# A gated feed-forward stage cut into five full blocks and a remainder pair, and a recurrence stage with its silu calls, small weight loads and first stores in another order

## The diff under test

Gated stage: the hidden features are cut into five blocks of 128 and a remainder of 42. The remainder's value and gate columns are put side by side in a padded weight tile (columns 0 to 41 and 64 to 105), so that one pair of matmuls makes both; its products are laid on partitions 0 to 41 and 64 to 105, and its share of `down` is four matmuls of 42 rows at partitions 0 and 64 in turn. The remainder is computed first; `down` begins with it and takes the last full block last; `prepare` is split into `moments` and `normalise`, a block apart, and GpSimd's addition of b2 waits for the normalisation. Recurrence: the silu of z is done in two halves, each behind two silu calls of u under the same table; 19 small weight DMAs go out on SyncE's queue instead of ScalarE's; the zero rows are stored later; the first chunk's first delta rows are stored ahead of the second chunk's normalised rows.

```diff
-            def silu_u(f, half):
...
+            def silus(c, half):
+                f = c + 1
+                if f < NC:
+                    for q in (2 * half, 2 * half + 1):
...
+                        act.activation(u_at(f, q)[:], p_f[(q + 2) % 3][:], ACT.Silu, bias=cb[:, q:q + 1]).then_inc(s_u, 1)
+                if c >= 0:
+                    z = sz[c % 2][:, 2 * half:2 * half + 2]
+                    act.wait_ge(s_zr, 4 * c + 4)
+                    act.activation(z, z, ACT.Silu).then_inc(s_sz, 1)
                 if f > 0 or half > 0:
                     act.preload_act_table_set("natural_log_exp_and_others")
-            def silu_z(c):
...
             def front(c, n):
-                if n == 2 and c >= 0:
-                    silu_z(c)
+                if n in (3, 5) and c >= -1:
+                    silus(c, (n - 3) // 2)
...
-                dve.wait_ge(s_sz, c + 1)
+                dve.wait_ge(s_sz, 2 * c + q // 2 + 1)
...
             load_x(0)
...
+            for dst, nm in ((cb, "L0_attn_conv_b"), (dtb, "L0_attn_dt_proj_b"), (dpar, "L0_attn_D_param")):
+                for q in range(Q):
+                    sp.dma_start(dst[:, q:q + 1], A[nm].unsqueeze(1)[q * P:(q + 1) * P, :]).then_inc(s_w, 16)
...
+            sp.dma_start(w_out[:], A["L0_attn_out_proj_w"].rearrange("(q p) n -> p q n", p=P)).then_inc(s_w, 16)
+            store_xn(0)
+            load_x(1)
             for k in range(NS - 1):
                 for b in range(B):
                     sp.dma_start(rows(k, tile_slot(b * WPB), 1, -1), zrow[0:1, :]).then_inc(s_zeros, 16)
-            store_xn(0)
-            load_x(1)
             spread_bc(0)
-            store_xn(1)
             store_delta(0, 0)
             spread_delta(0, 0)
+            store_xn(1)
```

```diff
+FB, REST = HID // P, HID % P
+RG = 64
...
+            sp.wait_ge(s_pad, 1)
+            for f in range(DH):
+                for at, col in ((0, HID + FB * P), (RG, FB * P)):
+                    sp.dma_start(w1r[:, f, at:at + REST],
+                                 A["L0_ffn_w1"][l, f * P:(f + 1) * P, col:col + REST]).then_inc(s_w1l, 16)
             for f in range(DH):
                 sp.dma_start(w1[:, f], A["L0_ffn_w1"][l, f * P:(f + 1) * P, :]).then_inc(s_w1l, 16)
...
+            def up_rest(c):
+                if c == 0:
+                    pe.wait_ge(s_w1l, 16 * 3 * DH)
+                else:
+                    pe.wait_ge(s_hid, (FB + 1) * c - 1)
+                pe.wait_ge(s_hT, c + 1)
+                k = (FB + 1) * c % 2
+                for f in range(DH):
+                    ins = pe.matmul(p_a[k][0:RG + REST, :], w1r[:, f, :], hT[:, f, :], start=(f == 0), stop=(f == DH - 1))
+                ins.then_inc(s_w1, 1)
             def down(c):
...
-                pe.wait_ge(s_hid, NJ * (c + 1))
+                pe.wait_ge(s_hid, (FB + 1) * c + 1)
+                for q in range(2):
+                    for at, j0 in ((0, q), (RG, 2 + q)):
+                        pe.matmul(p_y[:, j0 * D:(j0 + 1) * D], hidr[at:at + REST, q * P:(q + 1) * P], w2r[at:at + REST, :],
+                                  start=(q == 0), stop=False, skip_group_check=True)
+                pe.wait_ge(s_hid, (FB + 1) * c + FB)
                 for half in range(2):
+                    for js in (range(FB - 1), range(FB - 1, FB)):
+                        if half == 0 and js[0] > 0:
+                            pe.wait_ge(s_hid, (FB + 1) * (c + 1))
+                        for j0 in (2 * half, 2 * half + 1):
+                            for j in js:
+                                ins = pe.matmul(p_y[:, j0 * D:(j0 + 1) * D], hid[:, j, j0 * P:(j0 + 1) * P], w2[:, j, :],
+                                                start=False, stop=(j == FB - 1), skip_group_check=True)
                     ins.then_inc(s_w2, 1)
...
+            def gate_rest(c):
...
+                for q, at in enumerate((0, RG)):
+                    cols = slice(q * CH // 2, (q + 1) * CH // 2)
+                    ins = dve.scalar_tensor_tensor(out=hidr[at:at + REST, :], in0=p_a[k][RG:RG + REST, cols],
+                                                   scalar=b1[0:REST, 0, FB:FB + 1], in1=gg[k][0:REST, cols], op0=ALU.add,
+                                                   op1=ALU.mult)
+                ins.then_inc(s_hid, 1)
...
+            dve.memset(w1r[:], 0.0).then_inc(s_pad, 1)
...
             for c in range(NC):
-                for j in range(3):
-                    gate(c, j)
+                gate_rest(c)
+                gate(c, 0)
                 if c + 1 < NC:
-                    prepare(c + 1)
-                for j in range(3, NJ):
+                    moments(c + 1)
+                gate(c, 1)
+                if c + 1 < NC:
+                    normalise(c + 1)
+                for j in range(2, FB):
                     gate(c, j)
                 if c + 1 < NC:
                     turn(c + 1)
...
         def _(pool):
             for c in range(NC):
                 if c + 1 < NC:
                     rsqrt(c + 1)
+                    pool.wait_ge(s_norm, c + 2)
```

More of the change, by code:

```diff
@@ L366, in in_z @@
                 act.activation(sz[f % 2][:, q], p_f[(q + 1) % 3][:], ACT.Copy).then_inc(s_zr, 1)
-            def silu_u(f, half):
[L369 to L375, removed]
+            def silus(c, half):
+                f = c + 1
+                if f < NC:
+                    for q in (2 * half, 2 * half + 1):
+                        old = f * Q + q - 6
+                        if old >= 0:
+                            act.wait_ge(s_ac, old * NG + 1)
+                            act.wait_ge(s_du, old + 1)
+                        act.wait_ge(s_cv, 4 * f + q + 1)
+                        act.activation(u_at(f, q)[:], p_f[(q + 2) % 3][:], ACT.Silu, bias=cb[:, q:q + 1]).then_inc(s_u, 1)
[3 more added lines that the diff above has]
+                    act.activation(z, z, ACT.Silu).then_inc(s_sz, 1)
                 if f > 0 or half > 0:
                     act.preload_act_table_set("natural_log_exp_and_others")
-            def silu_z(c):
-                act.wait_ge(s_zr, 4 * c + 4)
-                act.activation(sz[c % 2][:], sz[c % 2][:], ACT.Silu).then_inc(s_sz, 1)
-                act.preload_act_table_set("natural_log_exp_and_others")
             def x_proj(f):
@@ L424, in front @@
                     in_x(f, 2 * n + 1)
-                elif n in (3, 5):
-                    silu_u(f, (n - 3) // 2)
                 elif n == 6:
@@ L467, in decay @@
                                    scale=am[:, q, j, g:g + 1]).then_inc(s_ex, 1)
[L469 to L477, removed]
             for n in range(STEPS):
@@ L694, in _ @@
             sp.dma_start(cw[:], A["L0_attn_conv_w"].rearrange("(q p) n -> p q n", p=P)).then_inc(s_cw, 16)
+            for dst, nm in ((cb, "L0_attn_conv_b"), (dtb, "L0_attn_dt_proj_b"), (dpar, "L0_attn_D_param")):
+                for q in range(Q):
+                    sp.dma_start(dst[:, q:q + 1], A[nm].unsqueeze(1)[q * P:(q + 1) * P, :]).then_inc(s_w, 16)
+            sp.dma_start(w_xp[:], A["L0_attn_x_proj_w"].rearrange("(q p) n -> p q n", p=P)).then_inc(s_w, 16)
+            sp.dma_start(w_dt[:], A["L0_attn_dt_proj_w"]).then_inc(s_w, 16)
+            for a in range(4):
+                sp.dma_start(am[32 * a:32 * a + 32].rearrange("p q j g -> p (q j) g"),
+                              A["L0_attn_A_log"][:, 4 * a:4 * a + 4].rearrange("(r p) g -> p r g", p=32)).then_inc(s_w, 16)
+            sp.dma_start(w_out[:], A["L0_attn_out_proj_w"].rearrange("(q p) n -> p q n", p=P)).then_inc(s_w, 16)
+            store_xn(0)
+            load_x(1)
             for k in range(NS - 1):
@@ L1153, in gated @@
     w1 = sb("w1", [P, DH, 2 * HID])
-    w2 = sb("w2", [BJ, NJ, D])
-    b1 = sb("b1", [BJ, 2, NJ])
+    w1r = sb("w1r", [P, DH, RG + REST])
+    w2 = sb("w2", [P, FB, D])
+    w2r = sb("w2r", [RG + REST, D])
+    b1 = sb("b1", [P, 2, FB + 1])
     b2 = sb("b2", [P, D])
@@ L1161, in gated @@
     st, mv, rstd = sb("gst", [P, CT, 6]), sb("gmv", [P, CT, 2]), sb("grstd", [P, CT])
-    gg = [sb(f"gg{k}", [BJ, CH]) for k in range(2)]
-    hid = sb("ghid", [BJ, NJ, CH])
+    gg = [sb(f"gg{k}", [P, CH]) for k in range(2)]
+    hid = sb("ghid", [P, FB, CH])
+    hidr = sb("ghidr", [RG + REST, CH // 2])
     p_tr = ps("p_tr", DH * CH)
@@ L1166, in gated @@
     p_y = ps("p_y", CT * D)
+    s_pad = sem("g_pad")
     s_w1l, s_w2l, s_b1l, s_ln, s_b2l = (sem("g_" + n) for n in ("w1_loads", "w2_loads", "b1_loads", "ln_loads", "b2_load"))
@@ L1187, in _ @@
             load_h(1)
-            for j in range(NJ):
-                n = BLK[j]
-                sp.dma_start(w2[0:n, j, :], A["L0_ffn_w2"][l, j * BJ:j * BJ + n, :]).then_inc(s_w2l, 16)
+            for at in (0, RG):
+                sp.dma_start(w2r[at:at + REST, :], A["L0_ffn_w2"][l, FB * P:HID, :]).then_inc(s_w2l, 16)
+            sp.dma_start(w2[:], A["L0_ffn_w2"][l, 0:FB * P, :].rearrange("(j p) d -> p j d", p=P)).then_inc(s_w2l, 16)
```

(76 more changed lines are left out.)

## The program it belongs to

```python
# gated feed-forward, HID = 682, both layers; 8192 rows of 256
h = shift_token(x)
h = (h - mu) / sqrt(var + 1e-05) * lg + lb
a, g = split(h @ w1 + b1, 2)        # 2 x 682 columns
x = x + (a * gelu(g)) @ w2 + b2
# recurrence
x, z = split(layernorm(hidden) @ in_proj_w.T, 2)
u = silu(causal_conv(x) + conv_b)
dt, B_ssm, C_ssm = split(u @ x_proj_w.T)
delta = softplus(dt @ dt_proj_w.T + dt_proj_b)
h_t = exp(delta_t * A) * h_{t-1} + delta_t * u_t * B_t
y_t = sum_n h_t * C_t
out = ((y + u * D_param) * silu(z)) @ out_proj_w.T
```

## The kernel as it stood

| | us |
|---|---|
| median of 3 runs | 6307.5 |
| lowest, highest | 6300.15, 6309.89 |
| profiled execution | 6312.57 |
| its span | 6310.7 |
| TensorE busy in the span | 5316.9 (84%) |
| VectorE busy in the span | 4383.3 (69%) |
| ScalarE busy in the span | 2837.8 (45%) |
| GpSimd busy in the span | 3317.5 (53%) |
| first gated stage, 2965.7 to 3555: TensorE, VectorE, ScalarE busy | 535.42, 195.68, 67.23 |
| second gated stage, 4640 to 5220: TensorE, VectorE, ScalarE busy | 527.38, 191.18, 68.52 |
| recurrence, 300 to 500: VectorE, GpSimd, TensorE, ScalarE busy | 193.02, 179.94, 142.64, 140.77 |

### One profiled run, no edit

How to read it: one execution, slowest core, us unless ns; L and a number is a source line. 1 busy time by engine, 2 the same in 40 slices (tenths; PEclk the granted TensorE clock), 3 DMA queues, 4 the chain that set the end, 5 groups by cost and what they waited for, 6 DMA issues and landing times. The chain is left out here.

```text
span 6310.7 us, 79281 instructions
## 1 busy us (share of the span) xinstructions
PE 5316.9 (84%) x26028; PEld 3098.1 (49%) x26028; DVE 4383.3 (69%) x8780; ACT 2837.8 (45%) x6006; POOL 3317.5 (53%) x1922
## 2 busy tenths in 40 slices
PE   6777777777758999998999899999979998996877
PEld 2222222222215666665555466666645555554755
DVE  4999999999996777776333377777743336662348
ACT  5777766767744555554111255555521112331233
POOL 5989989899874444442001244444410005775424
PEclk8888888878869999999999999999999999998988
DMA  5455555455521111111111111111111115443855
GB/s 125 121 119 136 127 128 127 116 135 129 126 70 58 47 43 47 40 46 53 40 50 41 45 34 34 33 33 35 33 53 41 50 34 188 133 135 102 220 170 189
DMA packets 501132, 549.84 MB, mean 87 GB/s; under 512 B 71782, under 2 KB 401382, under 8 KB 496629
## 3 DMA queue, kind: packets, MB, share of 16 engines
q1 hardware_dynamic: 459140, 522.51, 30.5%
q10 hardware_dynamic: 13936, 20.08, 0.9%
q0 software_dynamic: 27648, 2.19, 0.4%
HBM read 395.60 MB, written 218.35 MB: 97 GB/s over the span
## 5 line engine op out<-in xcount | busy, mean ns | idle before, releaser
L616 POOL TENSOR_TENSOR db<-durep,brep 128x2048 f32<-128x2048 f32 x256 | 1160.6, 4534 | 175.8 <-DVE p_h L523 160.8
L1096 POOL TENSOR_TENSOR rn<-n,mhalf 128x16 f32<-128x16 f32 x128 | 374.9, 2929 | 1080.1 <-DVE n L1054 1080.1
L466 ACT ACTIVATE p_h<-dlrep,am 128x512 f32<-128x512 f32 x1024 | 704.0, 691 | 205.7 <-DVE hh L534 169.5
L321 PE MATMUL p_acc<-hh,fold 128*32 128x512 f32 x2048 | 354.8, 772 | 492.3 <-DVE hh L534 492.1
L523 DVE TENSOR_TENSOR_SCAN p_h<-p_h,hlast,db 128x512 f32<-128x512 f32 x576 | 715.6, 1271 | 0.0
L1337 POOL TENSOR_TENSOR grstd<-grstd,mhalf 128x4 f32<-128x4 f32 x32 | 32.6, 1018 | 1027.2 <-DVE grstd L1284 1027.2
L1269 ACT ACTIVATE gg<-p_g,b 114x512 f32<-114x512 f32 x192 | 131.9, 687 | 977.3 <-PE p_a L1224 977.2
L938 ACT ACTIVATE probT<-p_t 128x512 f32<-128x512 f32 x256 | 152.8, 597 | 819.6 <-PE p_t L855 819.6
L534 DVE TENSOR_TENSOR hh<-p_h,crep 128x512 f32<-128x512 f32 x768 | 511.7, 666 | 0.0
L800 PE MATMUL p_qk<-wqkv,hT 128*128 128x512 f32 x1024 | 487.4, 599 | 2.5 <-DVE rot_sin L1048 1.6
L1801 POOL DMA_INDIRECT dispatched<-xe,idx x384 | 395.4, 1030 | 130.7 <-issue 113.8
(11 more groups left out here) (251 smaller groups left out, 11841.2 us busy)
## 6 DMA issues: line engine op xcount, KB each, us to landing
dlrep<-delta_rows SPq DMA_DIRECT2D x256, 256.0 KB
durep<-drive_rows SPq DMA_DIRECT2D x256, 256.0 KB
ew<-in_L_ffn_w SPq DMA_DIRECT2D x192, 176.0 KB
brep<-bc_rows SPq DMA_DIRECT2D x64, 256.0 KB
crep<-bc_rows SPq DMA_DIRECT2D x64, 256.0 KB
delta_rows<-dl SPq DMA_DIRECT2D x64, 256.0 KB
drive_rows<-du SPq DMA_DIRECT2D x64, 256.0 KB
hx<-stream SPq DMA_DIRECT2D x256, 64.0 KB, 2.0
```

The costliest lines, as they stand in the source:

```text
L321: ins = pe.matmul(p_acc[32 * j:32 * j + 32, :], fold[:], hh[s % 2][:, j], start=False, stop=(g == NG - 1), skip_group_check=True)
L466: act.activation(p_h[:, (i % BANKS) * CH:(i % BANKS + 1) * CH], dlrep[use % 2][:, j], ACT.Exp, scale=am[:, q, j, g:g + 1]).then_inc(s_ex, 1)
L616: pool.tensor_tensor(out=db[s % 2][:], in0=durep[use % 2][:], in1=brep[c % 2][:, g:g + 1, :].to_broadcast([P, 4, CH]), op=ALU.mult).then_i ...
L1096: pool.tensor_tensor(out=rn[k][:], in0=n2[k][:], in1=mhalf[:], op=ALU.pow).then_inc(s_rn, 1)
```

## A guess before measuring

It took TensorE, busy about 91% of the time, to bound both gated stages and VectorE the recurrence. Its terms, 57 + 80 + 12 + 5 - 4 = 150 us, gave 6157 us, range 6135 to 6190.

## Measured

Change in run time: -3.3%.

The kernel after takes 6094.18 us (median of 8 runs, 6089.25 to 6106.67) against 6308.01 us before (8 runs, 6300.15 to 6310.09). The ratio is 0.9668, 95% interval 0.9657 to 0.9678: 213.8 us less, where 150 us were forecast.

A forecast was written before the change was run, and what follows sets the result against it.

The forecast's parts named there:

- the price of the waits on TensorE: Gated stages: each TensorE wait that goes shortens the kernel one for one, over 2 x 16 chunks.
- wait behind the normalisation: Gated stages, TensorE before the block behind the next chunk's normalisation: 56.8 us in all, 1.89 us in the chunk shown.
- wait for the last product: Gated stages, w2 matmuls: 26.0 us of waiting goes, as the remainder and four blocks go ahead of that product.
- Removed matmuls: Gated stages, TensorE: 24 up matmuls a chunk become 22, saving 55 to 60 us over 32 chunks; 57 summed.
- Removed waits: Gated stages, TensorE: waits behind the normalisation and for the last product go, 83 us together, 75 to 83 expected, 80 summed.
- Overlap of the 42-row matmuls: Gated stages: the remainder's w2 matmuls, at partitions 0 and 64 in turn, may overlap, saving 0 to 25 us; 12 taken.
- the way in which the kernel could have become slower: Gated stages, strongest rival: TensorE waits for PSUM or weights over 5 us a chunk, about 6330 us; slower given 0.02.
- Silu in halves: Recurrence: VectorE's waits of 4.6 us a chunk become twice about 2.3 us, so nothing gained.
- The start: Start of the recurrence: first delta store some 7 us earlier, sharing DMA engines with B and C, so 5 us saved.
- Four more loads ahead of w1: Gated stages: the extra loads cost perhaps 2 us a layer, 4 us charged in the sum.

## Review

### Why the prediction was right in direction and wrong in size

The main cause of the outcome is the gated stage on TensorE. With the new gated stage alone, beside the old recurrence, the kernel took 6108.7 us against 6303.6 us: 194.9 us of the 213.8 us that the whole change brings. An undisturbed chunk of 512 rows went from 35.00 to 29.65 us from start to start, and one in two no longer takes 36.7 us. The step of the prediction that failed is the price of the waits on TensorE: they were counted at their own length, and the lower clock behind them, 24 us in all, was left out; several smaller terms were sized too low as well.

Where the 5.35 us of a chunk and the rest come from, by starts in the timelines:

| part | forecast, us a chunk | measured, us a chunk | over 32 chunks |
|---|---|---|---|
| two up matmuls less (four instructions of 0.43 us) | 1.7 to 1.9 | 1.72 | 55 |
| wait behind the normalisation, with its slow first matmul | 1.9 | 2.05 + 0.09 | 64 (30 waits) |
| wait for the last product | 0.8 | 0.82 | 26 |
| overlap of the 42-row matmuls (8 in 1.06 us, before 8 in 1.75 us) | 0.4 | 0.68 | 22 |
| fall of TensorE's clock, 1.69 us in 14 of 28 intervals | 0 | 0.85 | 24 |

These are 191 us of the 196.1 by which the two gated stages became shorter in the profiled executions; the other 5 lie about the first and last chunks and were not split up, but for a fall of 1.7 us in the first interval of the first stage.

- **Removed matmuls: right.** The prediction gave 57 us for 24 up matmuls becoming 22; four instructions at 0.43 us over 32 chunks are 55 us.
- **Removed waits: right in mechanism, 80 us against 90 us.** The prediction added the idle times of TensorE before the last up block (1.89 us a chunk) and before the w2 matmuls, 83 us, and took 80. The profile counts idle time from a matmul's modelled end; from start to start the first wait was 2.05 us, and 0.09 more in the matmul behind it. The cause was as stated: VectorE's normalisation of the next chunk took 3.33 us beside an addition on GpSimd and held the product that the last up block needed. With GpSimd's addition held behind it (one line) the normalisation took 1.38 us and the kernel 6222.7 us against 6302.3; with the two cut around a product and the addition left free, the normalisation took 3.11 us, no one waited, and the kernel took 6218.4 us. The Trainium skill, page "SBUF — State Buffer", section "SBUF: two separate sides", describes an exclusive lock on a port pair that certain VectorE operations and GpSimd share, held for a whole instruction, so that the other is blocked and not slowed. The trace agrees: of the 128 operations of the normalisation, one in each of 30 groups of four took 2.35 to 2.36 us and the others 0.40 to 0.41 us; each of the 30 long ones ended 0.15 us behind an addition of 2.34 to 2.35 us.
- **The clock: the step that failed.** The prediction valued each wait at its own length and put no term on the clock. The wait also cost what came behind it: in every second chunk TensorE ran 3.4 us of what followed at the lower level (granted clock 0.50), which made the chunk 1.69 us longer, 24 us in all. With the normalisation alone moved, by the cut around a product and the wait on GpSimd, the kernel became 89.0 us shorter, all chunks took 32.9 us and the clock was 1.00 over 400 us. With both undone in the new kernel, 98 us came back, and 17 of 28 chunks were long. It is the largest term that was left out, and not the whole of the miss: with 24 us more the sum would have been 174 us. The Trainium skill, page "TensorE: Matmul & The Clock Gate", section "HAM oscillation — how this bites in real kernels", tells of a clock that is lost in every iteration to a wait for a DMA, there of 3 to 5 us. Here 2 us in a chunk of 35 us were enough, but in about half of the chunks only.
- **Which chunks are hit stays open.** With only the w2 matmuls reordered, so that the 0.8 us wait went and the 2 us wait stayed, 3 of 28 chunks were hit and the kernel took 6249.2 us, 54.4 us less where 26 were expected. No chunk was hit in any of the five kernels that lack the 2 us wait, and no second wait is needed, since with the 2 us wait alone 17 of 28 were hit in another. Each fall begins 0.2 to 1.4 us behind the end of such a wait. Within one kernel hit and spared chunks have the same work and the same wait; what decides between 3 and 17 was not found. The counts are of one execution each.
- **Overlap of the 42-row matmuls: right in kind, undervalued.** The w2 matmuls of the remainder lie at partitions 0 and 64 in turn and were expected to overlap in part. 12 us were taken, the middle of a range of 0 to 25; 0.68 us a chunk are 22 us. TensorE did not wait for PSUM or weights, the way in which the kernel could have become slower.
- **Silu in halves: right, its waits brought no gain.** The prediction expected fewer and longer waits of VectorE. It waited 61.1 us for exponentials in 46 pieces before and 62.8 us in 32 pieces after. Each merged piece is longer by what it saves in number.
- **The start: mis-sized, 5 us forecast, 10.5 us measured, and 17.1 us by the end of the recurrence.** The prediction counted the earlier first store of delta and forgot that the small loads left ScalarE. ScalarE was held by issuing them until 15.06 us; without them its first normalisation starts at 10.34 us instead of 16.36. The delta store went out at 51.47 us instead of 64.66, and the first scan started at 74.55 us instead of 85.08. ScalarE's first activation of the delta projection (50.79 and 45.42 us) shows 5.4 us of this as the loads' part, so that about 5.1 are left for the order of the stores, close to the 5 forecast.
- **A term that the prediction did not have: 5.2 us in the recurrence.** Between the first scan and the last product the kernel after is 5.2 us shorter, and one small operation makes up all of it. VectorE's negation of the next chunk's means (128x4) took 0.38 to 0.94 us in 13 chunks before, each time ending 0.02 to 0.03 us behind a multiplication of GpSimd that had started ahead of it; after, it met none and took 0.17 us throughout. With the new gated stage beside the old recurrence it was as slow as before; with the new recurrence and the normalisation of the gated stage put back it was fast. So the new order of the recurrence brought it, though which of its edits did was not run alone.
- **Not traced:** 1.3 us in the exit of the recurrence, and 4.0 and 2.5 us in the first attention stage and behind the gated ones, where nothing was changed. The mean granted clock of the first attention stage was 0.986 before and 0.990 after; in the six other kernels, with the same code there, the stage took 1067.4 or 1067.5 us at 0.986 in two and 1063.9 to 1064.2 us at 0.990 in four.
- **Four more loads ahead of w1: 4 us charged, nothing measured.** From a gated stage's first DMA to its first transposes it takes 9.2 us in both stages, before 9.6 and 10.2, and the first up matmul waits for VectorE, 1.8 us in both kernels, and for no load.

Together 55 + 64 + 26 + 22 + 24 + 17 = 208 us, of 213.8 in the medians and 219.6 between the profiled executions. The forecast of 150 us missed the clock (24 us) and 12 us of the start and recurrence, took 10 us too few for the waits and 10 too few for the overlap, charged 4 us for loads that cost nothing, and took 2 too many for the removed matmuls.

### What to carry to other kernels

A wait of about 2 us on TensorE in a dense loop cost nearly twice its length in about half of the chunks here (2.05 us and 1.69 us more), because matmuls behind it ran at the lower clock: look at the starts of the same instruction in each iteration, and where they alternate between two periods, price the wait with the clock. Before cutting up an engine's work to hide it, see what runs beside it; here one semaphore wait on GpSimd, which moved an addition that nobody was waiting for, gave 80 us alone, the reordering on VectorE alone gave 84, and both together 89. Issuing 19 small loads on ScalarE's queue held ScalarE until 15.06 us: put such loads on the engine that has nothing to compute at the start.

### What the runs showed of the hardware

- A float32 operation of VectorE on a 128x256 tile took 0.40 us alone and up to 2.36 us beside a GpSimd addition of 2.35 us; four of them 1.38 and 3.33 us.
- A small VectorE operation (128x4) took 0.17 us alone and up to 0.94 us beside a GpSimd multiplication of 1.25 us that had started ahead of it; it ended 0.02 to 0.03 us behind that one.
- The granted clock fell to its lower level (0.50) behind a wait of 2.05 us in a stretch in which TensorE was otherwise busy, and not behind one of 0.82 us alone. It was back after 3.4 us, at a price of 1.69 us. How often it falls was 14 chunks of 28 in the kernel before and 3 and 17 in two others with the same wait.
- Matmuls of 42 rows at partitions 0 and 64 in turn, 256 columns, float32, ran at 0.133 us an instruction (8 in 1.06 us) beside 0.218 us for full ones (40 in 8.74 us).
- Taking one of three changes to the silu table and back (1.28 us each way) out of ScalarE's work per chunk brought VectorE nothing: it waited 61.1 us before and 62.8 us after, since each remaining stretch of silu grew.
